# Attention of 16 heads of 32: weights computed a second time with the keys on the partitions, instead of transposed

### What does this kernel compute?

```python
scores = jnp.einsum('bhqd,bhkd->bhqk', q, k) * scale
mask = encoder_attention_mask[:, None, None, :]
mask_value = jnp.finfo(scores.dtype).min
scores = jnp.where(mask, scores, mask_value)
attn = jax.nn.softmax(scores, axis=-1)
out = jnp.einsum('bhqk,bhkd->bhqd', attn, v)
out = out.transpose(0, 2, 1, 3).reshape(B, LQ, D)
```

### What does the change do?

In layers 0 and 1 the weights are computed by a second score product whose stationary operand is a block of 128 keys and whose moving operand is all 512 queries of a head, so that they come out with the keys on the partitions; nothing is transposed. The first product (queries on the partitions) remains, for the minima alone: VectorE's masked result goes to an unused tile. The minima, split into a high and a low part, are turned into rows by a small matmul and copied into 32 rows of the stacked queries that were zero for the first product; the stacked keys hold ones in the same rows, so the second product has the maximum already subtracted, and all contractions run over 128 rows. ScalarE takes the exponential of 128x512 from PSUM, with the mask as a bias per key. The sums come from a matmul with ones over pairs of weight tiles that GpSimd adds. The scores for the minima run about a unit and a quarter ahead. Layer 2 keeps the former function, renamed `attend_tiles`. Left out of the diff are declarations, the loads of constants, and the copies of the output.

```diff
-def attend(nc, name, lay, dram, spill):
+def attend_tiles(nc, name, lay, dram, spill):
...
+def attend(nc, name, lay, dram, spill):
...
+    G = 4
+    UNITS = B * G
+    LOADS = 24 * 16
+    STEPS = KT
+    AHEAD = 4
+    MASKED = 2.0 ** 100
...
+        score = [ctx.enter_context(nc.psum_tensor(f"{name}_score{i}", [P, S], F32)) for i in range(2)]
+        flat = [ctx.enter_context(nc.psum_tensor(f"{name}_flat{i}", [P, T], F32)) for i in range(2)]
+        head_out = ctx.enter_context(nc.psum_tensor(f"{name}_head_out", [P, T], F32))
+        sums = ctx.enter_context(nc.psum_tensor(f"{name}_sums", [P, T], F32))
...
+        q_st = [sb(f"q_st{i}", [P, HPG, T], F32R) for i in range(3)]
+        k_st = [sb(f"k_st{i}", [P, HPG, S], F32R) for i in range(3)]
...
+        shift = sb("shift", [P, QT, HPG, HR], F32R)
+        probs_t = [sb(f"probs_t{i}", [P, HPG, T]) for i in range(4)]
+        pair = [sb(f"pair{i}", [P, HPG, T]) for i in range(2)]
...
+            def load_qk(n):
+                b, g = divmod(n, G)
+                for j in range(HPG):
+                    others = [x for x in range(4) if x != j]
+                    of = slice(32 * j, 32 * j + 32)
+                    for at, hl in zip(others, (0, 1, 0)):
+                        sp.dma_start(q_st[n % 3][32 * at:32 * at + 32, j, :].bitcast(F32), spill["q"][b, hl, P * g:P * g + P][of]).then_inc(s_in[n % 3], 16)
+                    for at, hl in zip(others, (0, 0, 1)):
+                        sp.dma_start(k_st[n % 3][32 * at:32 * at + 32, j, :].bitcast(F32), spill["k"][lay, b, g, hl][of]).then_inc(s_in[n % 3], 16)
...
+            for n in range(1, UNITS + 1):
+                b, g = divmod(n, G)
+                if n + 2 < UNITS:
+                    sp.wait_ge(s_flat, HPG * STEPS * n)
+                    load_qk(n + 2)
...
+            def scores(n, t):
+                qt, j = divmod(t, HPG)
+                if t == 0:
+                    pe.wait_ge(s_in[n % 3], LOADS * (n // 3 + 1))
+                    pe.wait_ge(s_zero, n + 1)
+                if n and t == 3:
+                    pe.wait_ge(s_rca, 2 * n)
+                    pe.wait_ge(s_rcd, 2 * n)
+                elif n and t == 2:
+                    pe.wait_ge(s_low, TILES * n + 2)
+                elif n or t >= 2:
+                    pe.wait_ge(s_low, TILES * n + t - 1)
+                for s in range(2):
+                    last = pe.matmul(buffer(n, t)[:, 512 * s:512 * s + 512], q_st[n % 3][:, j, qt * P:qt * P + P], k_st[n % 3][:, j, 512 * s:512 * s + 512],
+                                     start=True, stop=True)
+                last.then_inc(s_qk, 1)
+            def turn_shift(n):
+                pe.wait_ge(s_shift, n + 1)
+                if n + 1 < UNITS:
+                    pe.wait_ge(s_low, TILES * (n + 1) + 1)
+                for qt in range(QT):
+                    last = pe.matmul(shift_buffer(n)[:, qt * P:qt * P + P], shift[:, qt, :, :].rearrange("p j c -> p (j c)"), ident_r[:, :], start=True, stop=True)
+                last.then_inc(s_row, 1)
+            def weights(n, kt, j):
+                at = HPG * (STEPS * n + kt) + j
+                if kt == 0 and j == 0:
+                    pe.wait_ge(s_rca, 2 * (n + 1))
+                    pe.wait_ge(s_rcd, 2 * (n + 1))
+                if at >= 2:
+                    pe.wait_ge(s_exp, at - 1)
+                pe.matmul(flat[j % 2][:, :], k_st[n % 3][:, j, kt * P:kt * P + P], q_st[n % 3][:, j, :], start=True, stop=True).then_inc(s_flat, 1)
+            def weigh(n, kt):
+                pe.wait_ge(s_exp, HPG * (STEPS * n + kt + 1))
+                if kt == 0:
+                    pe.wait_ge(s_v[n % 2], 16 * (n // 2 + 1))
+                    if n:
+                        pe.wait_ge(s_ou, n)
+                for j in range(HPG):
+                    last = pe.matmul(head_out[32 * j:32 * j + 32, :], v[n % 2][:, kt, 32 * j:32 * j + 32], probs_t[kt % 4][:, j, :], start=(kt == 0), stop=(kt == KT - 1))
+                last.then_inc(s_w, 1)
+            def sum_up(n, kp):
+                pe.wait_ge(s_pair, 4 * n + kp + 1)
+                if kp == 0 and n:
+                    pe.wait_ge(s_rec, n)
+                for j in range(HPG):
+                    last = pe.matmul(sums[32 * j:32 * j + 32, :], ones[:, :], pair[kp % 2][:, j, :], start=(kp == 0), stop=(kp == 3))
+                last.then_inc(s_sum, 1)
+            pe.wait_ge(s_const, 48)
+            pe.wait_ge(s_ident, 1)
+            for t in range(TILES):
+                scores(0, t)
+            scores(1, 0)
+            scores(1, 1)
+            turn_shift(0)
+            scores(1, 2)
+            scores(1, 3)
+            for n in range(UNITS + 1):
+                for k in range(STEPS):
+                    ahead, t = divmod(TILES * (n + 1) + AHEAD + 2 * k, TILES)
+                    for j in range(HPG):
+                        if n < UNITS:
+                            weights(n, k, j)
+                        if j in (1, 2) and ahead < UNITS:
+                            scores(ahead, t + j - 1)
+                    if k == 6 and n + 1 < UNITS:
+                        turn_shift(n + 1)
+                    if k:
+                        if n < UNITS:
+                            weigh(n, k - 1)
+                    elif n:
+                        weigh(n - 1, STEPS - 1)
+                    if n < UNITS and k in (4, 6):
+                        sum_up(n, k // 2 - 2)
+                    if n and k in (0, 2):
+                        sum_up(n - 1, k // 2 + 2)
+        @block.gpsimd
+        def _(pool):
+            def clear(n):
+                for j in range(HPG):
+                    last = pool.memset(q_st[n % 3][32 * j:32 * j + 32, j, :].bitcast(F32), 0.0)
+                last.then_inc(s_zero, 1)
...
+            def pair_up(n, kp):
+                pool.wait_ge(s_exp, HPG * (STEPS * n + 2 * kp + 2))
+                if 4 * n + kp >= 2:
+                    pool.wait_ge(s_sum, 4 * n + kp - 1)
+                pool.tensor_tensor(pair[kp % 2][:, :, :], probs_t[2 * kp % 4][:, :, :], probs_t[(2 * kp + 1) % 4][:, :, :], ALU.add).then_inc(s_pair, 1)
+            def normalise(n):
+                pool.wait_ge(s_rec, n + 1)
+                pool.wait_ge(s_ou, n + 1)
+                if n:
+                    pool.wait_ge(s_ot, n)
+                pool.tensor_tensor(out_n[:, :], out_u[:, :], rec[:, :], ALU.mult).then_inc(s_on, 1)
+            pool.memset(ones[:, :], 1.0).then_inc(s_init, 1)
+            pool.memset(shift[:, :, :, :].bitcast(F32), 0.0).then_inc(s_init, 1)
+            for i in range(3):
+                pool.wait_ge(s_init, 2 + i)
+                if i:
+                    pool.wait_ge(s_zero, i)
+                for j in range(HPG):
+                    last = pool.memset(k_st[i][32 * j:32 * j + 32, j, :].bitcast(F32), 1.0)
+                last.then_inc(s_init, 1)
+                pool.wait_ge(s_init, 3 + i)
+                clear(i)
+            pool.wait_ge(s_zero, 3)
+            convert_mask(0)
+            pool.wait_ge(s_const, 48)
+            pool.tensor_scalar(key_bias[:, :], key_u8[:, :], MASKED, -MASKED, ALU.mult, ALU.add).then_inc(s_key, 1)
+            convert_mask(1)
+            for n in range(UNITS):
+                if n:
+                    pair_up(n - 1, 3)
+                    if n + 2 < UNITS:
+                        pool.wait_ge(s_flat, HPG * STEPS * n)
+                        pool.wait_ge(s_pair, 4 * n)
+                        clear(n + 2)
+                        pool.wait_ge(s_zero, n + 3)
+                pair_up(n, 0)
+                if n:
+                    normalise(n - 1)
+                if n in (G, 2 * G):
+                    convert_mask(n // G + 1)
+                pair_up(n, 1)
+                pair_up(n, 2)
+            pair_up(UNITS - 1, 3)
+            normalise(UNITS - 1)
+        @block.scalar
+        def _(act):
+            def place(n):
+                act.wait_ge(s_row, n + 1)
+                for j in range(2):
+                    act.copy(q_st[n % 3][32 * j:32 * j + 32, j, :], shift_buffer(n)[32 * j:32 * j + 32, 0:T]).then_inc(s_rca, 1)
...
+                        for j in range(HPG):
+                            act.wait_ge(s_flat, HPG * (STEPS * n + k) + j + 1)
+                            col = KT * (n // G) + k
+                            act.activation(probs_t[k % 4][:, j, :], flat[j % 2][:, :], ACT.Exp, bias=key_bias[:, col:col + 1], scale=-1.0).then_inc(s_exp, 1)
...
+        @block.vector
+        def _(dve):
+            def maxima(n, t):
+                qt, j = divmod(t, HPG)
+                b = n // G
+                if n % G == 0 and t == 0:
+                    dve.wait_ge(s_mready, b + 1)
+                dve.wait_ge(s_qk, TILES * n + t + 1)
+                dve.tensor_tensor_reduce(out=unused[t % 2][:, :], in0=buffer(n, t)[:, :], in1=mask[b % 2][:, :], scale=1.0, scalar=3.0e38, op0=ALU.add, op1=ALU.min,
```

(182 more changed lines are left out.)

### Where does the old version spend its time?

One profiled execution on the slowest core, in us unless ns is written; L12 is line 12 of the kernel. 1 busy time (PEld: TensorE's weight loads), 2 busy tenths in 40 slices (PEclk: granted clock), 3 DMA queues, 4 the chain that ended last, 5 costly groups with the idle time before them and its releaser, 6 DMA issues. The chain is left out here.

```text
span 5832.7 us, 95159 instructions
## 1 busy us (share of the span) xinstructions
PE 4940.5 (85%) x36256; PEld 3379.5 (58%) x36256; DVE 3498.7 (60%) x5063; ACT 2480.7 (43%) x4357; POOL 1095.4 (19%) x969
## 2 busy tenths in 40 slices
PE   8995999899879999799699999999676686776866
PEld 7884777578756666678566666666432332332322
DVE  2114888654447777454377777777638448367285
ACT  2113777622247777222377777777310111111101
POOL 2003000043230000442400000000324133132141
PEclk9997999999989999899899999999888898888888
DMA  5443333222243332232311111110120000000000
GB/s 208 151 149 111 86 88 87 80 87 87 73 118 86 73 88 51 95 98 80 109 19 26 36 26 31 26 22 17 46 85 0 0 0 0 0 0 0 0 0 29
DMA packets 193113, 345.02 MB, mean 59 GB/s; under 512 B 21616, under 2 KB 65008, under 8 KB 190160
## 3 DMA queue, kind: packets, MB, share of 16 engines
q1 hardware_dynamic: 192720, 339.53, 20.3%
HBM read 240.88 MB, written 98.57 MB: 58 GB/s over the span
## 5 line engine op out<-in xcount | busy, mean ns | idle before, releaser
L712 DVE CUSTOM_DVE_ANT_0 at_probs<-at_score,at_mask 128x1024 f32<-128x1024 f32 x1024 | 1252.9, 1224 | 599.9 <-PE at_score L561 515.7
L683 ACT ACTIVATE at_probs<-at_probs,at_low 128x1024 f32<-128x1024 f32 x1024 | 1183.4, 1156 | 23.6 <-DVE at_low L712 23.6
L571 PE MATMUL at_half<-at_ident,at_probs 128*128 128x128 f32 x8192 | 1103.9, 279 | 50.3 <-DVE at_probs_t L699 44.6
L571 PEld LDWEIGHTS at_half<-at_ident,at_probs 128*128 128x128 f32 x8192 | 926.2, 144 | 319.9 <-issue 277.0
L561 PE MATMUL at_score<-at_k_st,at_q_st 96*128 96x512 f32 (+1 forms) x2048 | 769.0, 458 | 169.4 <-issue 90.2
L670 ACT COPY at_probs_t<-at_half 128x512 f32<-128x512 f32 x1024 | 601.1, 587 | 611.9 <-PE at_half L571 611.4
L699 DVE COPY at_probs_t<-at_half 128x512 f32<-128x512 f32 x1024 | 703.1, 687 | 8.0 <-PE at_half L571 8.0
L588 PE MATMUL at_head_out<-at_probs_t,at_v 128*32 128x128 f32 x16384 | 655.4, 281 | 2.7 <-issue 2.2
L561 PEld LDWEIGHTS at_score<-at_k_st,at_q_st 96*128 96x128 f32 (+1 forms) x2048 | 316.0, 194 | 340.0 <-DVE at_low L712 137.9
L1392 PE MATMUL mix_bank<-mix_xn,mix_gather 128*128 128x512 f32 x512 | 330.7, 738 | 211.2 <-POOL mix_xn L1526 210.8
L588 PEld LDWEIGHTS at_head_out<-at_probs_t,at_v 128*32 128x32 f32 x16384 | 394.6, 110 | 166.8 <-issue 164.9
(11 more groups left out here) (218 smaller groups left out, 7435.9 us busy)
## 6 DMA issues: line engine op xcount, KB each, us to landing
at_k_st<-spill_k SPq DMA_DIRECT2D x96, 512.0 KB, 9.1
ff_w_fc<-in_w_fc SPq DMA_DIRECT2D x128, 256.0 KB, 2.7
ff_w_pr<-in_w_pr SPq DMA_DIRECT2D x128, 256.0 KB, 2.9
at_q_st<-spill_q SPq DMA_DIRECT2D x96, 256.0 KB, 4.3
spill_k<-kv_k_hi SPq DMA_DIRECT2D x72, 256.0 KB, 2.0
spill_k<-kv_k_lo SPq DMA_DIRECT2D x72, 256.0 KB, 2.3
spill_v<-kv_v_st SPq DMA_DIRECT2D x72, 256.0 KB, 2.0
at_v<-spill_v SPq DMA_DIRECT2D x32, 512.0 KB, 4.1
```

The costliest lines, as they stand in the source:

```text
L571: last = pe.transpose(half[s][:, c * P:c * P + P], probs[t % HPG][:, (4 * s + c) * P:(4 * s + c + 1) * P], ident[:, :])
L683: act.activation(probs[t % HPG][:, :], probs[t % HPG][:, :], ACT.Exp, bias=low[n % 2][:, t:t + 1], scale=-1.0, accum_out=total[n % 2][:, t ...
L712: dve.tensor_tensor_reduce(out=probs[t % HPG][:, :], in0=score[t % 2][:, :], in1=of, scale=1.0, scalar=3.0e38, op0=ALU.add, op1=ALU.min, a ...
```

### What were the times without the change?

| what | value |
|---|---|
| median of three executions | 5843.48 us (5840.39 to 5851.93) |
| profiled execution, its own time | 5834.45 us |
| its span | 5832.7 us |
| busy over the span: TensorE matmul, VectorE, ScalarE, GpSimd | 85%, 60%, 43%, 19% |
| TensorE busy in 580 to 1100 us (inside layer 0's attention) | 510.12 of 520 us, granted clock 1.00 |
| VectorE, ScalarE, GpSimd busy in the same stretch | 433.32, 413.23, 0 us |
| layer 0's attention: first key transfer issued, first score matmul, last matmul | 541.5, 554.8, about 1140 us |
| tiles of scores done between 600 and 900 us | 134 (268 matmuls) |

### Faster or slower?

Slower: a run takes 2.0% more time than it did.

The changed kernel takes 5960.07 us (median of four executions, 5955.16 to 5968.41) against 5843.86 us for the kernel before on the same chip: 1.0198 times, with a 95% interval of 1.0181 to 1.0216. It is slower by 116 us. The profiled execution spans 5957.5 us.

What follows compares the result with a forecast made beforehand. TensorE was taken as the bound, busy 510 of 520 us in layer 0's attention. Per layer, 15 x 1.8 us plus 11 and early scores, less 34, saves 5 to 20; 30 for two layers gives 5810 us, range 5730 to 5895.

Steps and rivals of the forecast that it cites:

- 34 with waits: A unit of 16 tiles in the changed attention: 33.4 us of TensorE's work, 34 us once its waits are included.
- fit below: VectorE's and GpSimd's work in a unit was claimed to stay below TensorE's 33.4 us, 34 with waits.
- GpSimd's part: GpSimd's work in a unit: four sums of 128x2048, each about four times 1.32 us, 21 us plus 4.
- some 4 us: VectorE's work in a unit beside 16 x 1.23 us, added as one lump.
- The way to be slower: In-order TensorE waits on GpSimd's pair sums or output chain: 36.5 us a unit, near 5900 us; slower had chance 0.32.
- TensorE's sum: TensorE per unit: 64 score matmuls 25 us, values 5.1, sums by ones 2.6, turning minima 0.6; 33.4 us.
- The product with the values: On TensorE, 8 blocks of four 512-column matmuls a unit, at most four times 0.16 us each, about 5.1 us.
- The longer start of each attention: GpSimd's clearing, 17 us, then 18 tiles of minima at 1.3 us delay steady work some 34 us.
- The last unit: Each attention's final unit, with no scores to make, takes about 23 us and gives back 11.
- All 32 units of the kernel before: Old kernel's units on the path, each 16 tiles at 35.8 us, from 134 tiles in 300 us.

### Why was the prediction wrong?

The main cause of the slowdown is a hold between GpSimd and VectorE: while GpSimd adds a pair of weight tiles (4.59 us), VectorE's small shift operation, which makes the low part of the minima from SBUF data and is 0.19 us of work (16 numbers a partition), does not end before that addition does. It takes 4.45 us, VectorE's next minima come late, the matmul that turns the minima into rows waits for them, and TensorE stands still some 3.5 us in each of 30 units and then works at a lower granted clock. Leaving that one operation out brought the kernel from 5960.07 to 5791.13 us. Cutting GpSimd's addition into quarters, with all operations kept, brought it to 5795.45 us, and the held operation to 1.20 us.

- Forecast was 5810 us (5730 to 5895), by a unit (one batch and four heads) of 33.4 us of TensorE's work and "34 with waits". The step that failed is those waits: 0.6 us were allowed, and the unit took 38.5 us. With that hold gone or cut short it took 33.1 us, and the kernel came out at 5791 and 5795 us. That this is near the forecast is in part luck. With the additions in quarters layer 0's attention ended 8 us sooner than in the kernel before, as forecast (5 to 20 us a layer), but layer 1 took 53 us less and layer 2's untouched attention 24 us more, neither of which was forecast.
- The reason given for small waits was that VectorE and GpSimd "fit below" TensorE, by sums of busy time. GpSimd's part was right (four times 4.59 us and some 4 more). VectorE's "some 4 us" beside the maxima were 5.9 us for the shift in the mean of a stretch, 3.35 for the reciprocal and 1.4 for two copies, none of them priced by itself; with the 0.4 us that the shift takes when nothing holds it they are 5.1 us. So that sum was little off without the hold; the error is that the two engines were added up apart, as if they could not hold each other.
- The way to be slower was given as TensorE waiting for GpSimd's pair sums or for the output chain (reciprocal and division), near 5900 us. That waits would decide was right, and the pair sums do lie behind them, but through VectorE: TensorE waited for the minima. The chain was the lesser cost: with GpSimd's division moved behind the second pair sum, and nothing else changed, the kernel still took 5915.71 us.
- TensorE's sum came out close, by two errors that offset each other. The matmul of 512 columns was put at 0.393 us end to end. That is the length of one record; in the feed-forward of the kernel before the starts lie 0.227 us apart (1300.23, 1300.46, 1300.68 us), so the records overlap, and in the changed kernel they cost about 0.3: a step of one block of 128 keys, with eight of them and the product with the values, lasts 3.48 us. The product with the values was put at 0.64 us a block of four, from 16 records read as four groups of four matmuls; but the float32 matmuls of this product leave two records each (8 for four matmuls in the changed kernel), so it was two groups, and a block of four with 512 columns takes 0.99 us.
- The Trainium skill, in "TensorE: Matmul & The Clock Gate", sections "Single matmul latency" and "Back-to-back issue gap", keeps these apart: for bf16 at the full clock its formulas give, as estimates, a latency of 379 ns and an isolated spacing of 216 ns for 512 columns. The trace, with float32r, agrees within some 5%, with 0.39 and 0.227 us. The second section also gives 131 ns for a sustained stream of weight loads and matmuls; the feed-forward's 0.227 us does not bear that out here.
- The longer start of each attention was right: 34 us forecast, 33 measured in layer 0.
- The last unit was to take 23 us without scores to make. Its steps start at 1189.74, 1193.10 and 1197.33 us: 3.36 us without a matmul for the sums and 4.23 with one, hardly shorter than a step with scores (3.48). There TensorE waits for ScalarE's exponentials through two buffers, as the bracket in this timeline of the changed kernel says. That reading is from the trace alone; no run moved the order.

```profile
1193.10 0.73 PE L877 MATMUL at_flat<-at_q_st,at_k_st 128*128 128x512 f32 x2
1194.46 1.08 PE L877 MATMUL at_flat<-at_q_st,at_k_st 128*128 128x512 f32 x2 [0.62 <-ACT at_probs_t L1011]
```

- All 32 units of the kernel before were put at 35.8 us, from layer 0. Layer 1 had 120 tiles in 300 us, 40 us a unit, with six waits of about 5 us (29.7 us in all) that TensorE had there, one in each pass of its hardware loop. The changed program of TensorE has no loop there. By the trace this is most of why layer 1 lost only 26 us against layer 0's 75, and why it gained 53 us once the additions were in quarters; no run took the loop out by itself.

The hold between the engines is told by the Trainium skill: "GPSIMD Engine Reference", section "Specifications", says that GpSimd shares its SBUF interfaces with VectorE and contends with VectorE's instructions that run in a two-port mode or have two SBUF inputs. The trace agrees for two SBUF inputs: that shift operation took 4.45 us instead of 0.19. The one with a single SBUF input, which makes the high part, was held too, up to 4.31 us instead of 0.18; in which mode it ran no run shows. VectorE's minima, which read one operand from PSUM and one from SBUF, kept 1.2 us beside a running pair sum.

### What carries over to other kernels?

Ahead of giving work to GpSimd, list VectorE's operations that have only SBUF operands and stand on a chain. Both such operations of this attention, of 0.2 us, took up to the length of GpSimd's instruction. Shorter GpSimd instructions, or one such operation fewer, were each worth some 165 us here, while moving GpSimd's division within the order mainly changed which one was held: that gained 44 us. Price a matmul stream by the distance of starts, not by the length of a record, and count records per matmul.

### What did the runs show of the hardware?

- How long VectorE's operation is held depends on where in GpSimd's addition it starts. Leaving out the operation for the low part gained 169 us and moving GpSimd's division behind the second pair sum 44 us, but both together only 44 us: VectorE's remaining shift operation then began 0.26 us behind the start of a pair sum and was held 4.3 us.
- TensorE's idle time cost more than itself: after 3.78 us of waiting the granted clock of the next 4.4 us was 0.53, near the lower of its two levels (1.2 of 2.4 GHz), and the values' product took 1.94 us instead of 1.07.
- The untouched attention of layer 2 took 23 us more in the changed kernel (1272.0 us from its first to its last score load, against 1248.9), and as much with the low part left out (1271.9 us) or the additions in quarters (1272.5 us), so it does not hang on the hold. Its cause was not tried and stays open; TensorE shows waits of up to 1.3 us there with nothing in the profile to release them, 13 of them and 12.7 us in all between 3100 and 4100 us, that the kernel before does not show.
